# A new order of TensorE's work in the attention units, written as flat strings

## What was changed

The order of a unit, in which a string per key tile placed scores (digits), uses (`u`) and products (`P`) and a separate plan said which use comes next, becomes one flat string per kind of unit: `s` a score, `P` a product, `m` a maximum, `M` mT, `A` aT, `t j x r` the uses of the block's chain (turn, projection, turn of the layernorm's rows, routing). The five strings are new, and with them the places of mT and aT. In an ordinary unit the products stand in the same number, and two maxima no longer follow each other without a score between. ScalarE's copy of the finished products moves from ahead of exponential 7 to 6 (ordinary), 8 (post), 10 (end) and 7 (last); in post units its four layernorm activations move from behind exponentials 25, 27, 29 and 31 to behind 26, 28, 30 and 33, and the routing exponential from behind 47 to behind 46. What is computed is the same, and so is the count of instructions of each kind.

```diff
-P1_STEPS = [2, 3, 2, 3, 2, 3, 3, 3, 2]
-EARLY_STEPS = [2, 3, 2, 2]
 OPEN_EARLY = 4
-OPEN_STEPS = [3, 3, 3, 3, 3, 3, 3, 3, 4]
...
-POST = [(3, ("turn", 0)), (3, ("turn", 1)), (4, ("proj", 0)), (5, ("proj", 1)), (8, ("xnT", 0)), (8, ("xnT", 1)),
-        (9, ("route", 0)), (10, ("route", 1))]
-POST_USES = len(POST)
-NORMALISE_AT = [(6, 1), (6, 3), (7, 1), (7, 3)]
+POST_USES = 8
+
+COPY_AT = {"plain": 6, "post": 8, "end": 10, "last": 7}
+NORMALISE_AT = [26, 28, 30, 33]
+ROUTE_AT = 46
...
-ORDER_FIRST = ("0P12u3 0u1uP23u 01uPu23u 01uPu23 0u1uPu23u 0u123u 0uPu1uPu23u "
-               "01uPuu23 0uPu12u3 0u12uPu3 01u2uPu3 0uPu1u23u 01uPu23").split()
-ORDER_PLAIN = ("u01u2P3uu 01P23u 0u1Pu23 0u1uPu23u 01uP23u 0uP1u23u 01uPu2u3 "
-               "01uP2u3 0uP1u23 0u1uPu23 0uP1u23 0u1uPu2u3 01uPu23").split()
-ORDER_POST = ("0u1uPu2u3 01uPu23u 01u2u3Pu 0uP1u2u3 0uPuu1u23u 0P1u23u 0u12uP3 "
-              "0u12u3 0uPu1uPu23u 01u23uPuu 0u12uP3uu 0u12u3Pu 01uPu23").split()
-ORDER_END = ("u01u2P3uu 01P23u 0u1Pu23 0u1uPu23u 01uP23u 0uP1u23u 01uPu2u3 "
-             "01uP2u3 0uP1u23 0u1P23 0P123u 01P23 01P23").split()
-ORDER_LAST = ["012P3"] * (LAG + 1) + ["012P3u"] + ["012P3"] * (KT - LAG - 2)
...
+ORDER_FIRST = ("sPssmssmsmPssmssmPmssmssmPmsssmsmPmssmsmsssmsmPmsmPmssmssmPmmsssmPmssmssmssmPmsssmsmPmssmPMsmssm"
+              "ssmPmss")
+ORDER_PLAIN = ("msssmPsmssmPsmssAssmsmsPmsmsssmPmsssmsmPsmsmsPmssmPmssmssmPmssmsPmsmssPsmsmsssmPsMssmsmsPsmsmsss"
+              "msP")
+ORDER_POST = ("smsssmsmPmsssmPmsmsPmssmPmssAsmssmPmsssttsssmjsmssmsjsmPsmPmssmPmssxsmssmPmsmsPsxrssmsmsPMssmsrs"
+              "smsmsPmssmP")
+ORDER_END = ("smsmsssmsPssmsmsPmssmsPsmsAssmsmsPsmsmssPmsssmsmsPmssmsPmsmssPsmssmsPsmsmssPsssPsMssssPssP")
+ORDER_LAST = ("sssPssssPssssPssssPsAsssPssssPssssPssssPssssPssssPssssPssssPssssPs")
...
-                if s == LAG - 1 and hh == HG - 1 and not first:
+                n = s * HG + hh
+                if not first and n == COPY_AT[kind_name(**slot_kind(b, g))]:
                     copy_pv(*before(b, g))
-                n = s * HG + hh
                 act.wait_ge(st_ready, unit(b, g, QK_UNIT, n + 1))
...
-                        if kind["post"] and (s, hh) in NORMALISE_AT:
-                            normalise2(b - 1, NORMALISE_AT.index((s, hh)))
-                    if kind["post"] and s == KT - 2:
-                        route_exp(b - 1)
+                        n = s * HG + hh
+                        if kind["post"] and n in NORMALISE_AT:
+                            normalise2(b - 1, NORMALISE_AT.index(n))
+                        if kind["post"] and n == ROUTE_AT:
+                            route_exp(b - 1)
```

More of the change, by code:

```diff
@@ L58 @@
 P1_EARLY = 9
-P1_STEPS = [2, 3, 2, 3, 2, 3, 3, 3, 2]
-EARLY_STEPS = [2, 3, 2, 2]
 OPEN_EARLY = 4
-OPEN_STEPS = [3, 3, 3, 3, 3, 3, 3, 3, 4]
-assert len(OPEN_STEPS) == len(P1_STEPS) and sum(OPEN_STEPS) == P1_USES - OPEN_EARLY
-assert sum(P1_STEPS) == P1_USES - P1_EARLY and sum(EARLY_STEPS) == P1_EARLY
-assert len(P1_STEPS) + len(EARLY_STEPS) == KT
 SLOT_USES = P1_USES + 2
-POST = [(3, ("turn", 0)), (3, ("turn", 1)), (4, ("proj", 0)), (5, ("proj", 1)), (8, ("xnT", 0)), (8, ("xnT", 1)),
-        (9, ("route", 0)), (10, ("route", 1))]
-POST_USES = len(POST)
-NORMALISE_AT = [(6, 1), (6, 3), (7, 1), (7, 3)]
+POST_USES = 8
+COPY_AT = {"plain": 6, "post": 8, "end": 10, "last": 7}
+NORMALISE_AT = [26, 28, 30, 33]
+ROUTE_AT = 46
 HALVES = 2
@@ L147, in p_place @@
     return (g * KT + s) % P_RING
[L150 to L171, removed]
@@ L185 @@
-ORDER_LAST = ["012P3"] * (LAG + 1) + ["012P3u"] + ["012P3"] * (KT - LAG - 2)
[L188 to L203, removed]
-    return out
+ORDER_FIRST = ("sPssmssmsmPssmssmPmssmssmPmsssmsmPmssmsmsssmsmPmsmPmssmssmPmmsssmPmssmssmssmPmsssmsmPmssmPMsmssm"
+              "ssmPmss")
@@ new lines, with kind_name @@
+ORDER_PLAIN = ("msssmPsmssmPsmssAssmsmsPmsmsssmPmsssmsmPsmsmsPmssmPmssmssmPmssmsPmsmssPsmsmsssmPsMssmsmsPsmsmsss"
[4 more added lines that the diff above has]
+ORDER_LAST = ("sssPssssPssssPssssPsAsssPssssPssssPssssPssssPssssPssssPssssPssssPs")
+def kind_name(first, post, rest, early):
+    return "first" if first else "last" if not rest else "end" if not early else "post" if post else "plain"
@@ new lines, in slot_tiles, with slot_order @@
+def slot_tiles(**kind):
+    return {"first": ORDER_FIRST, "plain": ORDER_PLAIN, "post": ORDER_POST, "end": ORDER_END,
+            "last": ORDER_LAST}[kind_name(**kind)]
+def slot_order(**kind):
+    out, at = [], {c: 0 for c in "sPmMAtjxr"}
+    first_max = OPEN_EARLY if kind["first"] else P1_EARLY
+    for item in slot_tiles(**kind):
+        n = at[item]
+        at[item] += 1
+        if item == "s":
+            out.append(("score", (n // HG, n % HG)))
+        elif item == "P":
+            out.append(("pv", n - LAG))
+        elif item == "m":
+            n += first_max
+            out.append(("p1", n) if n < P1_USES and kind["rest"] else ("early", n - P1_USES))
+        else:
+            out.append(({"M": "mT", "A": "aT", "t": "turn", "j": "proj", "x": "xnT", "r": "route"}[item], n))
+    assert at["s"] == QK_UNIT and at["P"] == KT
+    assert at["m"] == (P1_USES - first_max if kind["rest"] else 0) + (P1_EARLY if kind["early"] else 0)
+    return out
@@ L207, with slot_plan @@
+def slot_plan(**kind):
+    return [use for use in slot_order(**kind) if use[0] not in ("score", "pv")]
 WARM_LAST = {("aT", 0): 3, ("turn", 0): 5, ("proj", 0): 3}
```

## The program it belongs to

```python
def attention(query, key, value, tau, delta, ...):
    q, k, v = heads(query @ Wq.T + bq), heads(key @ Wk.T + bk), heads(value @ Wv.T + bv)
    scores = jnp.einsum('bhqd,bhkd->bhqk', q, k)
    scores = scores * tau[:, :, None, None] + delta[:, None, None, :]
    scores = scores / jnp.sqrt(DK)
    x = jnp.einsum('bhqk,bhkd->bhqd', softmax(scores, axis=-1), v)
    return merged(x) @ Wo.T + bo

def experts(x, Wg, W1, b1, W2, b2):
    Sm = jnp.swapaxes(jax.nn.softmax(jnp.einsum('bsh,eh->bse', x, Wg), axis=-1), 1, 2)
    G, I = jax.lax.top_k(Sm, 128)
    ex = jnp.take_along_axis(x[:, None, :, :], I[..., None], axis=2)
    h1 = gelu(jnp.einsum('bekh,ehf->bekf', ex, W1) + b1[None, :, None, :])
    out = G[..., None] * (jnp.einsum('bekf,efh->bekh', h1, W2) + b2[None, :, None, :])
    return jnp.zeros_like(x).at[jnp.arange(b)[:, None, None], I].add(out)

x = x + attention(layernorm(x), ctx, ctx, tau, fside, ...)
x = x + experts(layernorm(x), ...)
```

## Baseline

| | before |
| --- | --- |
| time, median of 3 (lowest to highest) | 807.24 us (807.05 to 807.69) |
| the profiled execution: its time, its span | 805.86 us, 804.1 us |
| TensorE matmul busy | 748.8 us, 93% |
| VectorE busy | 625.1 us, 78% |
| ScalarE busy | 510.7 us, 64% |
| share of the chain of waits: TensorE | 83% |
| granted TensorE clock, mean of the execution | 0.963 |
| exponentials, x832 | 602 ns each |
| row maxima, x512 | 986 ns each |

### Profiler output for the unedited kernel

One profiled execution on the slowest core, in us unless ns is written; L12 is line 12 of the kernel. 1 busy time (PEld: TensorE's weight loads), 2 busy tenths in 40 slices (PEclk: granted clock), 3 DMA queues, 4 the chain that ended last, 5 costly groups with the idle time before them and its releaser, 6 DMA issues.

```text
span 804.1 us, 23354 instructions
## 1 busy us (share of the span) xinstructions
PE 748.8 (93%) x10165; PEld 383.3 (48%) x10165; DVE 625.1 (78%) x903; ACT 510.7 (64%) x979; POOL 93.2 (12%) x118
## 2 busy tenths in 40 slices
PE   7789899999999999999999999999999989458996
PEld 6544344444444544444454444444544324348995
DVE  7876998988998898989888988998898601775441
ACT  2373667778777777787677777776778895101331
POOL 2556300000001000000000000001000000302452
PEclk9898999999999999999999999999999999658998
DMA  8374506000001000000010000001000004950121
GB/s 273 94 190 131 144 6 227 13 12 22 2 22 54 22 3 22 3 23 9 15 54 22 10 15 23 2 22 55 3 2 2 2 2 155 373 204 21 33 34 20
DMA packets 33831, 47.06 MB, mean 59 GB/s; under 512 B 4072, under 2 KB 28340, under 8 KB 33316
## 3 DMA queue, kind: packets, MB, share of 16 engines
q1 hardware_dynamic: 31348, 41.60, 16.5%
q0 software_dynamic: 1536, 2.10, 1.6%
q10 hardware_dynamic: 848, 1.90, 0.7%
HBM read 33.47 MB, written 9.92 MB: 54 GB/s over the span
## 4 chain that ended last, share of the span: by engine, by line
PE 83%; DVE 6%; ACT 3%; issue 2%; DMA 2%; SPq 2%; POOL 1%; DVEq 0%; POOLq 0%; ACTq 0%
PE psum L1066 43%; PE psum L1160 22%; PE psum L1263 4%; PE psum L1273 3%; PE psum L1112 3%; ACT p_ring L908 2%; DVE k_st L1350 1%; PE psum L1223 1%; DMA kparts<-p_ring 1%; PE psum L1099 1%; DVE mx L1378 1%; PE psum L1105 1%; SPq L536 1%; PE psum L1008 1%; PE psum L991 1%
## 5 line engine op out<-in xcount | busy, mean ns | idle before, releaser
L908 ACT ACTIVATE p_ring<-psum 128x512 f32<-128x512 f32 x832 | 441.5, 602 | 145.4 <-PE psum L1066 143.2
L1378 DVE TENSOR_REDUCE mx<-psum 128x1 f32<-128x802 f32 (+1 forms) x512 | 485.9, 986 | 51.3 <-PE psum L1066 36.6
L1066 PE MATMUL psum<-q_st,k_st 101*32 101x512 bf16 x3328 | 276.4, 381 | 6.0 <-ACT p_ring L908 5.3
L1066 PE MATMUL psum<-k_st,q_st 99*32 99x401 bf16 (+1 forms) x3808 | 246.3, 335 | 0.3
L1160 PE MATMUL psum<-p_ring,v_sb 128*32 128x512 f32 x1664 | 216.4, 593 | 0.0
L1066 PEld LDWEIGHTS psum<-k_st,q_st 99*32 99x32 bf16 x3808 | 93.9, 96 | 144.5 <-DVE mx L1378 53.9
L1066 PEld LDWEIGHTS psum<-q_st,k_st 101*32 101x32 bf16 x3328 | 88.0, 96 | 146.6 <-ACT p_ring L908 101.9
L742 POOL TENSOR_TENSOR ve<-mv,eps_sb 128x2 f32<-128x2 f32 (+1 forms) x10 | 1.9, 193 | 586.3 <-DVE mv L1427 586.2
L954 ACT ACTIVATE hT<-psum,b_sb 128x128 f32<-128x128 f32 x64 | 17.4, 382 | 81.5 <-PE psum L1263 81.5
L1160 PEld LDWEIGHTS psum<-p_ring,v_sb 128*32 128x32 f32 x1664 | 49.8, 110 | 26.4 <-ACT pv_sb L891 3.3
L1401 DVE RECIPROCAL rden<-psum 128x16 f32<-128x16 f32 x16 | 4.1, 257 | 39.6 <-PE psum L1099 39.6
(11 more groups left out here) (151 smaller groups left out, 526.1 us busy)
## 6 DMA issues: line engine op xcount, KB each, us to landing
k_st<-in_w SPq DMA_DIRECT2D x6, 1024.0 KB, 11.5
q_st<-qparts SPq DMA_DIRECT2D x84, 64.0 KB, 2.3
wslot<-in_w SPq DMA_DIRECT2D x4, 1024.0 KB, 9.8
k_st<-kparts SPq DMA_DIRECT2D x18, 208.0 KB, 4.6
qparts<-p_ring SPq DMA_DIRECT2D x6, 384.0 KB, 4.8
x_res<-in_x SPq DMA_DIRECT2D x4, 512.0 KB, 8.9
out_x<-x_res SPq DMA_DIRECT2D x4, 512.0 KB, 3.0
xn_rows<-xn SPq DMA_DIRECT2D x4, 512.0 KB, 3.5
```

What stands on the lines that cost most here:

```text
L908: act.activation(p_ring[:, p_place(g, s), hh, :], st[:, ST_PLACE[n], :], ACT.Exp).then_inc(exp_done, 1)
L1066: ins = pe.matmul(place[lo:lo + HSLOT, :], weights[:, lo:lo + HSLOT], moving, start=True, stop=True)
L1378: dve.tensor_reduce(mx[:, t * HG + hh, half:half + 1], w[:, :, 0:HALF[half][1]], AX.XY, ALU.max) \
```

## Measured

Change in run time: -1.2%.

| | before | after |
| --- | --- | --- |
| time, median of 6 runs each | 806.23 us (804.84 to 807.69) | 796.61 us (795.89 to 797.82) |
| ratio, 95% interval | | 0.9882 (0.9868 to 0.9896) |
| profiled execution: time, span | 805.86, 804.1 us | 796.15, 794.4 us |
| busy TensorE, VectorE, ScalarE | 748.8, 625.1, 510.7 us | 742.1, 627.3, 512.6 us |
| granted clock, mean | 0.963 | 0.963 |

A forecast was written before the change was run, and what follows sets the result against it. TensorE's stream was taken to bound the attention units, with some 1.1 us lost in each, about 18 us over 16. A third won back, 0.35 to 0.4 us a unit, 6 us in all, gave 801 us, between 794 and 809.

The forecast's parts named there:

- the busy TensorE hides stalls: Attention units: TensorE is busy 35.43 of 35.45 us, but overlapping matmuls hide its waits for a free bank.
- about 1.1 us a unit at stake: Attention unit: work of 34.3 us against 35.45 us, so some 1.1 us lost where TensorE waits for a free bank.
- the price of single pieces: Attention unit: score 0.215 us, maximum 0.35, product 0.86, turns 0.16 and 0.59, adding up to 34.3 us of work.
- the turn of the maxima, taken at 0.16 us: Attention unit: one of the two turns counted in TensorE's unhindered work, at 0.16 us.
- a third of it: Each attention unit: a third of the lost time is won back, 0.35 to 0.4 us a unit.
- 6 us in all: Whole kernel: the gain of 0.35 to 0.4 us a unit gives 6 us, for 801 us.
- something more: Three post units: an extra gain beyond the about 18 us that could be won, given no size.
- all 16 units: Attention: the change lies on the path in every one of 16 units, 16 x 1.1, about 18 us to win.
- the change spreads the uses evenly: Attention units: no work added or removed; spread uses let a maximum or score meet a free bank more often.
- costs nothing by itself: ScalarE's copy of the products: moving it has no cost of its own.
- The forecast for the other side: Maxima too close for VectorE around products, or post units' chain waiting: 0.3 us lost a unit, 812 us; slower 0.22.

## Looking back

### Why the prediction was right, and where it was too small

The main cause of the measured outcome: TensorE, whose ordered stream is the critical path through all attention units, stalls less, because the new order has scores and other uses meet free PSUM banks more often. In an ordinary unit the stalls that can be read between its items fell from 1.4 to 1.0 us and the unit from 35.45 to 35.05 us; all ten ordinary units gave 5.5 us, the three post units (a block's first, with the projection and routing of the block before) 2.7, the end and last units (the last two of the 16) 1.0, together 9.2 of the 9.7 us between the two spans. It is mainly the scores that wait less: the waits of their weights for ScalarE's exponentials fell from 101.9 to 64.2 us, those of the maxima's weights for VectorE only from 53.9 to 51.8 us. Each engine's busy time per instruction stayed. What brings this about is no single move but the new pattern of scores and maxima together with the new places of the two turns (of the maxima, mT, and of the attention, aT): with the copy at its new place, either alone made an ordinary unit longer, 35.71 and 35.62 us, and both made it 35.05 us, where the old order took 35.45.

- That the busy TensorE hides stalls, and that they are what can be won: right. The forecast had about 1.1 us a unit at stake from the price of single pieces; read item by item (a score, a maximum, a product) it was 1.4 us in an ordinary unit. Part of the difference is the turn of the maxima, taken at 0.16 us; in the new order the next item starts 0.06 us behind it, so the rest was a wait. Its busy time alone, 35.43 of 35.45 us, would have ruled any gain out.
- That a third of it comes back, 0.35 to 0.4 us a unit: about right for ordinary units. The middle one gained 0.40 us, and the ten on average 0.43 us cut at TensorE's first matmul or 0.55 us cut at ScalarE's first exponential. The third itself was a guess, with no term behind it.
- The term that was mis-sized: "6 us in all" over 16 units. The step gave every unit the same gain and left "something more" of the post units out of the sum. Post units gained 0.9 us each (1.1 by TensorE's first matmul) and the end unit 0.8, twice the forecast rate and more, while the first gained nothing, since its string is unchanged; so "all 16 units" was wrong too. In the post units before, two stalls of 0.40 and 0.27 us stood at a single spot, where ScalarE's layernorm activations came between the exponentials. Measured 9.6 us against 6, 796.6 us against 801, inside the range of 794 to 809. About 1 us of the distance to 801 is the old kernel's own time, 807.24 us in the three runs that the forecast started from and 806.23 us in six.
- The reason given, that the change spreads the uses evenly: only half right. Parting the one pair of maxima of the old ordinary and end strings moved nothing (ratio 0.9997, 0.9986 to 1.0008), while four pairs put into the new string cost 6.0 us. So single maxima matter in the new string, but they do not make the gain by themselves. The whole new pattern with the turns at their old places among the uses gave nothing in an ordinary unit either (35.71 us against 35.45).
- That moving the copy of the products "costs nothing by itself": right only for the new place. With the copy back ahead of exponential 7 in the new order the kernel lost 5.8 of its 9.6 us, because the turn of the attention, which the new string has earlier, then stood 0.67 us for it in each ordinary unit, and a score stood 1.04 us in the end unit. The copy's place is a condition of the turn's. Likewise the two turns: at their old places in the new pattern they cost 7.5 us; at the new places in the old pattern they won nothing (ratio 1.0001, 0.9988 to 1.0014; each ordinary unit was 0.17 us longer).
- The forecast for the other side, maxima too close for VectorE's 986 ns around the products, or the post units' chain waiting: not met. VectorE's idle time before the maxima fell from 51.3 to 45.8 us. But a maximum can stand so for VectorE: with the turn of the maxima put back at its old place among the uses, the maximum behind it waited 0.53 us for VectorE, and the order was nearly as slow as the old one.

What stays open: how much of the gain each single change of place in the new strings brings. The runs show that it can't be split into parts that add up, not which smallest set of them would keep it. The new pattern with both the turns and the copy at their old places was not run. In the post units the copy's new place brought nothing (43.67 us with it put back, 43.64 without); their other changes (string, layernorm activations, routing exponential) were not taken apart. About 0.5 us of the difference between the spans lies outside the units, less than the spread of the runs.

### What to carry to other kernels

When one engine's ordered stream bounds the kernel and the others are 80 to 90% busy behind two or three buffers, a stretch that reads 99.9% busy, as here 35.43 of 35.45 us, can still hide several per cent of stalls (here 1.4 us, 4%): subtract what unhindered items take, item by item, and list the stalls with what each waited for. Move the items that wait; parting a pair where nothing waited was worth nothing. And change order, handover points and the other engines' places together, since a good place for one (a copy one exponential earlier) is a condition of another's (the turn that reads it), and judge each new order as a whole by a measurement.

### What the runs showed that was not expected

One place in a neighbour's stream is worth more than the whole tuning of a unit: ScalarE's copy of the products ahead of exponential 7 instead of 6 made a stall of 0.67 us out of one of 0.10, against 0.40 us that the new order wins in that unit. And mT, the turn of the maxima, behind which the next item can start 0.06 us later, can cost 0.53 us: it takes its turn in a ring of two places, and VectorE takes 0.99 us for the maximum in the other. Two changes that each lengthened the unit, by 0.26 and 0.17 us, shortened it by 0.40 us together. And equal totals were not equal kernels: with the turns and their copy alone moved, the units took 1.6 us longer, and the profiled execution won it back ahead of them, where TensorE stayed at 2.4 GHz and in the old kernel's execution was at 1.2 GHz for some 7 us.
